# GpSimd takes the next step's statistics ahead of the four value gathers in an attention block

## The diff under test

On GpSimd, the call of `stats` is moved from behind the four value gathers to ahead of them. All waits and operations stay; only the place in the engine's order differs.

```diff
                 pool.tensor_tensor(v_lo[:, 0:KC, :], vraw[:, par, :, :], v_hi[:, 0:KC, :].bitcast(F32),
                                    ALU.subtract).then_inc(vc_lo, 1)
+                if not (last and n == N - 1):
+                    stats(J + 1, 1 - par)
                 if more:
                     wait_alone(pool, vc_lo, J + 1)
                     gather(v_rows, vraw, vg_in, idx, (n + 2) % N, par)
-                if not (last and n == N - 1):
-                    stats(J + 1, 1 - par)
                 if n == N - 1 and not last:
 
                     wait_alone(pool, kg_in[1], (g * 4 + 4) * 64)
```

## The program it belongs to

```python
q = _rmsnorm(q, q_norm_w)          # per token and head: q * rsqrt(mean(q*q) + EPS) * w
k = _rmsnorm(k, k_norm_w)
q, k = _rope(q, pos), _rope(k, pos)
kc = k_cache[block_table].reshape(bsz, L, HK, D)      # paged gather, L = 512
vc = v_cache[block_table].reshape(bsz, L, HK, D)
k_all, v_all = concat([kc, k]), concat([vc, v])
scores = einsum('bqhd,bkhd->bhqk', q, repeat(k_all)) * SCALE
probs  = softmax(where(valid, scores, -1e30))
o      = einsum('bhqk,bkhd->bqhd', probs, repeat(v_all))
return einsum('bse,de->bsd', o.reshape(bsz, seqlen, HQ * D), Wo)
```

## Baseline

| what | value |
|---|---|
| profiled execution, its own time | 1627.66 us |
| its span in the profile | 1625.9 us |
| TensorE matmul busy | 1554.2 us, 96% of the span |
| VectorE busy | 1178.9 us, 73% |
| ScalarE busy | 908.1 us, 56% |
| GpSimd busy | 787.5 us, 48% (none in the first sixth of the span) |
| chain that ended last, by engine | PE 80%, DVE 6%, POOL 4%, ACT 3%, issue 3% |
| mean granted TensorE clock | 0.989 of full speed |

### One profiled run, no edit

One profiled execution on the slowest core, in us unless ns is written; L12 is line 12 of the kernel. 1 busy time (PEld: TensorE's weight loads), 2 busy tenths in 40 slices (PEclk: granted clock), 3 DMA queues, 4 the chain that ended last, 5 costly groups with the idle time before them and its releaser, 6 DMA issues.

```text
span 1625.9 us, 26850 instructions
## 1 busy us (share of the span) xinstructions
PE 1554.2 (96%) x8792; PEld 1260.5 (78%) x8792; DVE 1178.9 (73%) x2603; ACT 908.1 (56%) x2323; POOL 787.5 (48%) x1004
## 2 busy tenths in 40 slices
PE   6999899898999999999999999999999999989988
PEld 4777544446888888888888888888888888878876
DVE  1566772216888888788878888887888888778856
ACT  2555621114666666666666666666666666656631
POOL 0000003004666666666666666666666666666411
PEclk8999999998999999999999999999999999999999
DMA  7134113101222222222122212212221221131102
GB/s 264 66 129 142 40 57 112 59 7 52 82 61 61 78 74 57 67 78 68 56 82 68 73 59 76 69 55 79 65 77 48 87 73 61 50 91 48 53 2 90
DMA packets 68978, 118.56 MB, mean 73 GB/s; under 512 B 15338, under 2 KB 24938, under 8 KB 68850
## 3 DMA queue, kind: packets, MB, share of 16 engines
q1 hardware_dynamic: 52466, 83.37, 16.1%
q0 software_dynamic: 16384, 33.59, 7.1%
HBM read 109.56 MB, written 7.34 MB: 72 GB/s over the span
## 4 chain that ended last, share of the span: by engine, by line
PE 80%; DVE 6%; POOL 4%; ACT 3%; issue 3%; SPq 2%; DMA 1%; DVEq 0%; POOLq 0%; ACTq 0%
PE ps_t L857 13%; PE ps_o L657 10%; PE ps_o L659 9%; PE ps_o L658 9%; PE ps_o L814 4%; PE ps_q L814 4%; PE ps_q L659 3%; PE ps_q L658 3%; PE ps_q L657 3%; PE ps_a L695 2%; PE ps_a L657 2%; PE ps_a L658 2%; PE ps_a L659 2%; PE ps_b L659 2%; PE ps_b L657 2%
## 5 line engine op out<-in xcount | busy, mean ns | idle before, releaser
L568 POOL DMA_INDIRECT kraw<-in_L_cond_k_cache_dram,idx_a x200 | 198.7, 994 | 312.7 <-DMA mask_scratch<-maskall 232.4
L1267 ACT ACTIVATE sm<-sm,mn 128x640 f32<-128x640 f32 x256 | 211.3, 826 | 237.5 <-DVE mn L1702 237.5
L1595 DVE TENSOR_TENSOR pT_lo<-ps_t,pT_hi 128x512 fp32r<-128x512 f32 x320 | 219.9, 687 | 84.9 <-ACT pT_hi L1195 84.7
L1195 ACT ACTIVATE pT_hi<-ps_t 128x512 fp32r<-128x512 f32 x320 | 188.8, 590 | 86.9 <-PE ps_t L857 86.9
L568 POOL DMA_INDIRECT vraw<-in_L_cond_v_cache_dram,idx_a x200 | 194.1, 970 | 85.1 <-issue 46.3
L857 PE MATMUL ps_t<-ident,sm 128*128 128x128 f32 x1280 | 196.7, 276 | 6.7 <-ACT sm L1277 4.7
L857 PEld LDWEIGHTS ps_t<-ident,sm 128*128 128x128 f32 x1280 | 148.6, 141 | 55.2 <-DVE qT_lo L1595 19.1
L657 PE MATMUL ps_o<-pT_lo,v_hi 128*128 128x512 f32 x320 | 130.1, 407 | 0.0
L659 PE MATMUL ps_o<-pT_hi,v_hi 128*128 128x512 f32 x320 | 125.7, 393 | 0.0
L658 PE MATMUL ps_o<-pT_hi,v_lo 128*128 128x512 f32 x320 | 125.1, 391 | 0.0
L1702 DVE CUSTOM_DVE_ANT_0 sm<-ps_a,mask,qs 128x640 f32<-128x640 f32 x128 | 112.4, 878 | 13.2 <-PE ps_a L659 6.6
(11 more groups left out here) (235 smaller groups left out, 4163.6 us busy)
## 6 DMA issues: line engine op xcount, KB each, us to landing
tab<-tab_scratch SPq DMA_DIRECT2D x64, 256.0 KB, 2.7
wraw<-n_L_attn_weight_qkv_dram SPq DMA_DIRECT2D x8, 1536.0 KB, 7.0
wpraw<-_L_attn_weight_proj_dram SPq DMA_DIRECT2D x8, 1024.0 KB, 9.6
mask<-mask_scratch SPq DMA_DIRECT2D x64, 128.0 KB, 2.9
wtile<-in_L_cond_Wq_dram SPq DMA_DIRECT2D x28, 256.0 KB
wtile<-in_L_cond_Wo_dram SPq DMA_DIRECT2D x28, 256.0 KB
kraw<-in_L_cond_k_cache_dram,idx_a POOLq DMA_INDIRECT x200
vraw<-in_L_cond_v_cache_dram,idx_a POOLq DMA_INDIRECT x200
```

The source lines that it names most:

```text
L568: pool.indirect_dma_start(raw[:, par, c, :], None, rows_d, bass.IndirectOffsetOnAxis(idx[:, k:k + 1].bitcast(U32), 0)).then_inc(arrived[pa ...
L1195: act.activation(dst, src, ACT.Copy).then_inc(t_hi, 1)
L1267: act.activation(sm[:, h, :], sm[:, h, :], ACT.Exp, bias=mn[:, h:h + 1], scale=-1.0, accum_out=den[:, h:h + 1]).then_inc(e_done, 1)
L1595: dve.tensor_tensor(lo, src, hi.bitcast(F32), ALU.subtract).then_inc(t_lo, 1)
```

## Expected

TensorE's matmuls were taken to set the pace in the 64 attention steps, GpSimd counting only where its statistics come late. The terms +7 - 3 = +4 us gave about 1636.5 us, range 1627 to 1649 us.

## Timing with the edit

The kernel after takes 1633.18 us (median of 42 runs, 1627.39 to 1639.54), the kernel before 1631.08 us (median of 42 runs, 1627.14 to 1635.90). The profiled execution of after took 1632.44 us with a span of 1630.7 us, 4.8 us more than that of before.

The account below looks back on a forecast made before the run.

Parts of the forecast that it names:

- loss of 7: At the seven group ends: late statistics hold up the next scores, 10 us at most, perhaps 6 to 8; +7 in the sum.
- gain of 3: In the few steps where GpSimd is late: half a microsecond of slack takes perhaps 3 us of VectorE's 6.8 us wait.
- Ordinary steps gain and lose nothing: Statistics can't start earlier; the split ends 5 to 6 us later but had about 11 us to spare; GpSimd saves some 0.5 us.
- the open landing at the seven group ends: GpSimd waits openly for value gathers to land before copying indices, an estimate of 2 us; next statistics late by about 1.5 us.
- No slack after the group's end: After copies, key gathers and split, the next statistics had hardly any slack at 988.45 us, so they come about 1.5 us late.

## Afterwards

### Why the prediction was right, and where its terms were off

The prediction was a slightly slower kernel, 1636.5 us, +4 us as the sum of a loss of 7 and a gain of 3. Measured was 1633.18 us, +2.1 us by the medians (+2.8 by the ratio). The direction, the cause of the loss and the place of the gain hold. The sizes do not: loss and gain were both sized too small, by 4 and by 2 us, and a third term of 3.3 us was missing. That the sum came out near is in part luck, as these errors cancel. Another 1.4 us of the miss in the time itself is the start: the forecast stands on 1632.48 us, the median of three runs, where 42 runs gave 1631.08.

- **Ordinary steps gain and lose nothing: right.** The statistics wait for ScalarE's sum of squares in either order. GpSimd's idle time ahead of them grew from 0.58 to 1.11 us in the same step, the half microsecond that was forecast. Later key gathers and a later split of the values cost nothing that can be seen: outside the twelve steps named below, the steps sum to -0.2 us. With the wait for the landing moved to a later step, the new order was 4.2 us quicker than the old order with the same move (1630.66 and 1634.82 us).
- **The loss is the open landing at the seven group ends: right, and this is the main cause.** At a group's end GpSimd must see its last gathers landed before it writes the buffer of indices that they read. With the statistics behind the value gathers that time was hidden; with the statistics ahead, it stands open: 13.0 us in six waits (2.2 us each, from 1.8 to 3.1, against an estimate of 2 us). The prediction put the wait ahead of the copy of the indices; it is behind it, which changes nothing in the sum. The same place was idle for 0.58 us before, so 9.6 us are new, and 1.1 us more in the seventh end. From there the delay passes over the key gathers and the split to the next statistics, on to the key's rotation and to TensorE. The steps behind the group ends came 11.2 us later in all, 1.6 us each, against a forecast of 1.5 us each (10.5 us, written as 10) at most and 6 to 8 probably. With the wait for the landing moved one step later under the new order, and so hidden, this sum fell to 1.1 us, and the time from 1.0017 to 0.9997 of the kernel before. A delay of 1.1 us put at the same place under the old order cost 1.2 us at each of the seven places. The Trainium skill, in "DMA: Bandwidth & Descriptors", section "Anatomy of one DMA — SWDGE (gpsimd) path", gives a DMA issued by GpSimd a fixed cost of about 2.0 us, most of it the receipt of the last write. The trace agrees roughly: behind GpSimd's own time on the last gather (1.24 us from 981.33 us) it is 2.0 us until the operation that waited for it starts (984.55 us), and 2.0 to 2.1 us in three more of the six ends, but 3.0 and 3.3 us in the other two. These figures hold the passing of the waits themselves too, so they are upper bounds of the landing.
- **"No slack after the group's end": right.** The prediction read it from statistics that started with no idle time ahead of them. The delay passed on nearly one to one: 10.7 us opened, 11.2 us later. The slack that was to bring 10 down to 6 or 8 was not there. The reading was right here, but the sign is not a safe one: in steps like those at 582.9 and 730.9 us of the kernel before the statistics started with 0.07 us of idle time too, and with a microsecond of idle time ahead of them after the change these steps came only 0.03 us sooner or less.
- **The gain of 3 us: mis-sized.** It was taken from VectorE's 6.8 us of waiting, of which half a microsecond of slack in each case was to save a part. In fact four of the late steps were mended nearly whole, 1.27 us each, 5.1 us in all. In these steps the old order has a gap of 1.9 us between two key gathers, every 13th step (609, 849, 1088 and 1327 us). In the new order's trace, where the key gathers follow the value gathers without a break, none of the four gaps is there. So the saving was not 0.5 us of slack against a gap of 1.9, but the gap itself. What makes the gap was not tested.
- **The last group gives 3.3 us back: not foreseen.** There TensorE waits for weights of the feed-forward layer. It waited 3.40 us before and 1.60 us after, 1.8 us less; and in the kernel before the TensorE clock was granted at half (1.2 GHz) for 3.4 us as that wait ended, which cost 1.5 us more. After the change the clock stayed at 2.4 GHz. It is not simply that a late kernel waits less: the transfers of these weights began 5.6 us later too, and the eight small ones took 3.96 us to issue instead of 5.26. Of the other runs, the one that reached this place 4.0 us late (the wait for the landing moved, with the old order) waited 2.80 us, had the half clock as well, and won back only 0.5 us; the one 1.4 us late (the same move with the new order) waited 2.49 us, kept the full clock, and won back 2.4 us. With the added delay of 1.1 us at each end it waited only 0.18 us; the half clock lay from 1441.2 to 1444.6 us, ahead of the weights' landing, and 3.3 us were won back. With one trace of each kernel it stays open how much of the 3.3 us every execution has.

By the profiled executions the terms are +11.2, -5.1 and -3.3 us, +2.8 together, beside the +2.1 us of the medians.

### What to carry to other kernels

When operations change places in one engine's order, look not only at the two that swap but at the next wait behind them: what stood between an asynchronous transfer and the wait for its landing was hiding that landing. A cost that appears at a few places only (here 7 of 64 steps) can outweigh a gain elsewhere, and moving the wait to where the data are first needed should be judged against a control with the same move, since the move has a price of its own. An engine that is busy only 48% of the span can still have no slack in some steps; the rows to read are whether its operation started with idle time before it and whether another engine then waited for that operation. The first alone is not enough: GpSimd's statistics began without idle time in many steps in which nobody lost time by it.

### What the runs showed of the hardware that was not expected

- Gathers issued by GpSimd right behind other work of its own show a gap of 1.9 us in front of the second key gather in every 13th step, at the same gathers by count (the 114th, 218th, 322nd and 426th) in all three runs with the old order. With eight gathers in a row the gap was absent at all four places. In the run with the new order and `idx_b` computed at n = 1, it was back (1.97 us) at the one of the four places where that computation stands between the value and the key gathers, and absent at the other three. The profile puts it down to issue, and the cause stays open.
- The order of work on GpSimd changed next to nothing in the time of one gather: a median of 0.945 us, and 0.30 us between two, in both kernels. The first gather behind the statistics takes 1.08 to 1.09 us.
- The copy of 32 indices takes 0.21 us, and a chained second one, with one wait between, follows 0.17 us later. Ahead of the computation of `idx_b`, where five waits stand, four of them long met, it is 0.58 us; the difference of 0.4 us is put down to those four, which no run tells apart from the rest. With the wait for the landing moved under the old order, four such waits behind an operation of 0.23 us that they need not wait for left 0.19 us of idle time in most groups.
- TensorE's clock fell to half (1.2 GHz) for 3.4 us in the kernel before, from 1437.7 us, at the end of an idle time of 3.40 us, and with the wait for the landing moved under the old order from 1442.8 us, 1.3 us behind the end of an idle time of 2.80 us. It stayed at 2.4 GHz behind idle times of 2.49 us (the same move under the new order) and 1.60 us (the kernel after). What a wait costs TensorE can be more than the wait: 1.5 us here.
